# A gated cross-attention and mixture-of-experts block: another order in the first stage, split row transfers, and shared-expert products made by ScalarE and GpSimd

### What does this kernel compute?

```python
x = x + tanh(g_xattn) * attention(layernorm(x), ctx, Wq, Wkv, Wout)   # causal, 16 heads
h = layernorm(x)
scores = sigmoid(h @ gate_w.T)                 # 896 x 32
topk_idx = top4(scores + bias, within the best 2 of 4 groups)
topk_w = 2.0 * scores[topk_idx] / sum(scores[topk_idx])
out = sum_k topk_w[k] * (silu(h @ w1[e_k]) * (h @ w3[e_k])) @ w2[e_k]
shared = silu(h @ shared_gate) * (h @ shared_up) @ shared_down
x = x + tanh(g_ffn) * (out + shared)
```

### Which lines change?

The context is loaded first; the key/value weights are loaded once and doubled by ScalarE instead of by a second load; the tanh of the gates stands at the start, ahead of ScalarE's first work on data, and the table switches in the middle are gone. Two value jobs move behind the first scores. The second layer norm's statistics come in four groups (tiles 0-2, 3, 4-5, 6-7) instead of three. The row transfers are split into the 256 values, sent once normalised, and the 8 routing columns, sent once weighed; the residual goes to DRAM and back ahead of the latter. The products of the shared expert, formerly one VectorE operation each, are for three of four blocks a scaled ScalarE copy and a GpSimd product; one routing product also goes to GpSimd. The fillers on TensorE are 28 + 4 + 6 and 1 instead of 24 + 12 + 5 + 6 and 8, and the sums of parts start one turn earlier.

```diff
-STATS = [(0, 4), (4, 6), (6, 8)]
+STATS = [(0, 3), (3, 4), (4, 6), (6, 8)]
...
-        ADD_AT = [NPAIR, NPAIR + 1, NPAIR + 2, NPAIR + 2]
-        NWARM = 24
-        NWAIT = 8
+        ADD_AT = [NPAIR - 1, NPAIR, NPAIR + 1, NPAIR + 2]
+        NWARM = 28
+        NWAIT = 1
...
-        PRE = [(("wkv",), "act", 0), (("ctx",), "act", 1), (("k", 0, 0), "act", 2), (("k", 0, 1), "act", 3),
-               (("k", 1, 0), "dve", 4), (("k", 1, 1), "dve", 5), (("wq",), "act", 6), (("v", 0, 0), "act", 7),
-               (("v", 0, 1), "act", 0), (("h", 0), "dve", 1), (("h", 1), "dve", 4), (("q", 0, 0), "dve", 5),
+        PRE = [(("ctx",), "act", 1), (("wkv",), "dve", 0), (("k", 0, 0), "act", 2), (("k", 0, 1), "act", 3),
+               (("k", 1, 0), "dve", 4), (("k", 1, 1), "dve", 5), (("wq",), "act", 6), (("h", 0), "dve", 1),
+               (("h", 1), "dve", 4), (("v", 0, 0), "act", 7), (("v", 0, 1), "act", 0), (("q", 0, 0), "dve", 5),
                (("q", 0, 1), "dve", 6), (("v", 1, 0), "dve", 2), (("v", 1, 1), "act", 3), (("h", 2), "act", 4),
...
-        LATE = JOBS.index(("h", 2))
+        LATE = JOBS.index(("v", 1, 0))
... (SyncE)
             for n, (t0, t1) in enumerate(ROUTED):
                 sp.wait_ge(x1_ready, t1)
                 for two in range(2):
                     sp.dma_start(x1_v[two, :, t0:t1, :], x_sb[two * BP:two * BP + S, t0:t1, :]).then_inc(x1_out, 16)
-                if n == 1:
-                    sp.wait_ge(x1_out, 16 * 2 * len(ROUTED))
-                    sp.wait_ge(pT_done, HC * NT)
-                    sp.dma_start(x1c, x1_dram.rearrange("(t p) c -> p t c", p=P)).then_inc(x1c_in, 16)
                 sp.wait_ge(rows_h, t1)
+                for two in range(2):
+                    sp.dma_start(row_v[two, :, t0:t1, 0:H], rows[two * BP:two * BP + S, t0:t1, 0:H]).then_inc(rows_out, 16)
+            sp.wait_ge(x1_out, 16 * 2 * len(ROUTED))
+            sp.wait_ge(pT_done, HC * NT)
+            sp.dma_start(x1c, x1_dram.rearrange("(t p) c -> p t c", p=P)).then_inc(x1c_in, 16)
+            for n, (t0, t1) in enumerate(ROUTED):
                 sp.wait_ge(rows_weighed, n + 1)
-                for two in range(2):
-                    sp.dma_start(row_v[two, :, t0:t1, :], rows[two * BP:two * BP + S, t0:t1, :]).then_inc(rows_out, 16)
+                for two in range(2 - n):
+                    sp.dma_start(row_v[two, :, t0:t1, H:ROW], rows[two * BP:two * BP + S, t0:t1, H:ROW]).then_inc(rows_out, 16)
... (GpSimd)
+                    pool.tensor_tensor(etmp[:, :], EOH[0], score[:, :, :].unsqueeze(2).to_broadcast([P, MAXR, TOPK, E]),
+                                       ALU.mult).then_inc(picked, 1)
...
+                    for m in range(3):
+                        pool.wait_ge(sup_copied, m + 1)
+                        dst = sact[:, m % 2, m // 2 * HALF:(m // 2 + 1) * HALF]
+                        pool.tensor_tensor(dst, dst, attn_room[:, 0:HALF], ALU.mult).then_inc(sact_ready, 1)
... (ScalarE)
-            for two in range(2):
-                act.dma_start(wkv_sb[:, :, two, :], wkv.rearrange("(c p) l -> p c l", p=P)).then_inc(wkv_in, 16)
             ctx_v = ctx.rearrange("(t two) s c -> two s t c", two=2)
             for two in range(2):
                 act.dma_start(ctx_sb[two * BP:(two + 1) * BP, :, :], ctx_v[two, 0:BP]).then_inc(ctx_in, 16)
-            act.dma_start(wq_sb, wq.rearrange("(c p) n -> p c n", p=P)).then_inc(wq_in, 16)
+            act.dma_start(wkv_sb[:, :, 0, :], wkv.rearrange("(c p) l -> p c l", p=P)).then_inc(wkv_in, 16)
             act.dma_start(g_sb[:, 0:1], g_xattn.partition_broadcast(P)).then_inc(g_in, 16)
             act.dma_start(g_sb[:, 1:2], g_ffn.partition_broadcast(P)).then_inc(g_in, 16)
+            act.dma_start(wq_sb, wq.rearrange("(c p) n -> p c n", p=P)).then_inc(wq_in, 16)
...
+            nc.scalar.preload_act_table_set("exp_and_others")
+            act.wait_ge(g_in, 32)
+            nc.scalar.activation(tg_sb[:, :], g_sb[:, :], ACT.Tanh).then_inc(gates_done, 1)
             nc.scalar.preload_act_table_set("natural_log_exp_and_others")
+            act.wait_ge(wkv_in, 16)
+            copy(wkv_sb[:, :, 1, :], wkv_sb[:, :, 0, :]).then_inc(wkv_doubled, 1)
...
+            normalise_half(0)
             copy_mine(JOBS.index(("k", 0, 0)), JOBS.index(("k", 0, 1)))
-            normalise_half(0)
...
                 nc.scalar.activation(sact[:, m, half * HALF:(half + 1) * HALF], bank[MLP_BANKS[n][0]][:, 0:HALF], ACT.Silu).then_inc(sgate_ready, 1)
+                if n < 3:
+                    ...
+                    nc.scalar.activation(attn_room[:, 0:HALF], bank[MLP_BANKS[n][1]][:, 0:HALF], ACT.Copy,
+                                         scale=tg_sb[:, 1:2]).then_inc(sup_copied, 1)
... (VectorE)
             routing = choose(1)
-            for _ in range(6):
-                next(routing, None)
-            shared_act(0)
-            for _ in range(4):
-                next(routing, None)
-            shared_act(1)
             finish(routing)
...
             in_turns(weigh, place(1))
-            shared_act(2)
```

More of the change, by code:

```diff
@@ L233, in flamingo_block @@
         x_in = [sem("x_in0"), sem("x_in1")]
-        ctx_in, wkv_in, wq_in, wout_in = sem("ctx_in"), sem("wkv_in"), sem("wq_in"), sem("wout_in")
+        ctx_in, wkv_in, wkv_doubled, wq_in, wout_in = sem("ctx_in"), sem("wkv_in"), sem("wkv_doubled"), sem("wq_in"), sem("wout_in")
         gw_in, bias_in, g_in, sh_in = sem("gw_in"), sem("bias_in"), sem("g_in"), sem("sh_in")
@@ L258, in flamingo_block @@
         eoh_ready, pos_done, placed = sem("eoh_ready"), sem("pos_done"), sem("placed")
+        picked, sup_copied, sact3_ready = sem("picked"), sem("sup_copied"), sem("sact3_ready")
         ev_ready, split_ready, exp_read = sem("ev_ready"), sem("split_ready"), sem("exp_read")
@@ L339, in store_y @@
             eng.dma_start(out_v[:, t0:t1, :], x1c[:, t0:t1, :]).then_inc(out_done, 16)
+        row_v = token_rows[1:1 + NTOK, :].rearrange("(t two s) c -> two s t c", two=2, s=S)
         block = stack.enter_context(nc.Block())
@@ L373, in _ @@
             x1_v = x1_dram.rearrange("(t two s) c -> two s t c", two=2, s=S)
-            row_v = token_rows[1:1 + NTOK, :].rearrange("(t two s) c -> two s t c", two=2, s=S)
             for n, (t0, t1) in enumerate(ROUTED):
@@ L473, in _ @@
                 t0, t1 = ROUTED[n]
-                pool.wait_ge(eoh_ready, n + 1)
                 if n == 0:
+                    pool.wait_ge(eoh_ready, 1)
+                    pool.tensor_tensor(etmp[:, :], EOH[0], score[:, :, :].unsqueeze(2).to_broadcast([P, MAXR, TOPK, E]),
+                                       ALU.mult).then_inc(picked, 1)
                     pool.wait_ge(split_ready, 1)
+                else:
+                    for m in range(3):
+                        pool.wait_ge(sup_copied, m + 1)
+                        dst = sact[:, m % 2, m // 2 * HALF:(m // 2 + 1) * HALF]
+                        pool.tensor_tensor(dst, dst, attn_room[:, 0:HALF], ALU.mult).then_inc(sact_ready, 1)
+                    pool.wait_ge(eoh_ready, 2)
                 for t in range(t0, t1):
@@ L500, in _ @@
             pool.wait_ge(zero_row_out, 16)
-            pool.wait_ge(rows_out, 16 * 2 * len(ROUTED))
+            pool.wait_ge(rows_out, 16 * 2 * 2 * len(ROUTED))
             pool.wait_ge(tokens_ready, 1)
@@ L524, in fill_pre @@
                 if kind == "wkv":
-                    pe.wait_ge(wkv_in, 32)
+                    pe.wait_ge(wkv_doubled, 1)
                     for c in range(4):
@@ L585, in _ @@
             for n, (job, _, _) in enumerate(PRE[:LATE]):
-                if job == ("ctx",):
-                    stay_warm(12, 7)
+                if job == ("wkv",):
+                    stay_warm(4, 7)
                 if job == ("k", 0, 0):
                     pe.wait_ge(zero_tile, 2)
[L590 to L593, removed]
+                    stay_warm(6, 7)
                 if job[0] != "v":
@@ L601, in fill_late @@
                 for n in range(first, last + 1):
-                    fill_pre(n, JOBS[n])
+                    job = JOBS[n]
+                    if job[0] != "v":
+                        fill_pre(n, job)
+                    elif job[2] == 0:
+                        fill_values(n, job[1])
             def scores(t):
@@ L749, in entries, with shared_up @@
                 last.then_inc(entries_done, 1)
-            def shared_up(n):
+            def shared_up(n, parts_=(0, 1)):
                 half, m = n // 2, n % 2
@@ L763, in shared_up @@
                 if n == 3:
-                    pe.wait_ge(sact_ready, 1)
-                for dst, w in ((bank[MLP_BANKS[n][0]], shg_sb), (bank[MLP_BANKS[n][1]], shu_sb)):
+                    pe.wait_ge(sup_copied, 1)
+                for part in parts_:
+                    dst, w = bank[MLP_BANKS[n][part]], (shg_sb, shu_sb)[part]
                     for c in range(HC):
@@ L768, in shared_up @@
                                   c == 0, c == HC - 1)
```

(101 more changed lines are left out.)

### Where does the old version spend its time?

One profiled execution on the slowest core, in us unless ns is written; L12 is line 12 of the kernel. 1 busy time (PEld: TensorE's weight loads), 2 busy tenths in 40 slices (PEclk: granted clock), 3 DMA queues, 4 the chain that ended last, 5 costly groups with the idle time before them and its releaser, 6 DMA issues.

```text
span 169.7 us, 3549 instructions
## 1 busy us (share of the span) xinstructions
PE 141.2 (83%) x1283; PEld 93.9 (55%) x1283; DVE 101.2 (60%) x339; ACT 66.1 (39%) x145; POOL 56.9 (34%) x86
## 2 busy tenths in 40 slices
PE   6969799999999579788887888849939999999740
PEld 6957364677766448546554665414414446667640
DVE  0328787688888667987899951213102227338992
ACT  0429965455448646345450320314314353222100
POOL 7875415144440000250001527754764740000000
PEclk9999999999999999999999999999996999999998
DMA  5999999999999995000076123441331315970006
GB/s 129 202 270 386 379 320 300 319 310 310 301 304 310 310 325 180 4 2 0 8 216 202 53 72 96 108 112 38 83 92 40 86 46 164 421 299 2 0 0 216
DMA packets 35726, 29.77 MB, mean 175 GB/s; under 512 B 4110, under 2 KB 34098, under 8 KB 35710
## 3 DMA queue, kind: packets, MB, share of 16 engines
q1 hardware_dynamic: 31422, 25.38, 50.3%
q0 software_dynamic: 1200, 3.00, 6.7%
q10 hardware_dynamic: 3088, 1.18, 3.5%
HBM read 22.27 MB, written 7.63 MB: 176 GB/s over the span
## 4 chain that ended last, share of the span: by engine, by line
PE 53%; DVE 17%; DMA 10%; issue 9%; ACT 7%; ACTq 1%; SPq 1%; DVEq 0%
PE bank L514 43%; PE bank L517 9%; DMA attn_room<-in_ctx 5%; DMA probs_room<-x_dram 3%; DVE w_sb L1444 2%; DMA x_dram<-x_sb 2%; ACT pT_room L924 2%; DVE w_sb L1445 1%; ACT rows L928 1%; DVE onehot L1418 1%; DVE probs_room L1465 1%; ACT hT L924 1%; ACT bank L924 1%; DVE ob_lo L1436 1%; DVE st L1165 1%
## 5 line engine op out<-in xcount | busy, mean ns | idle before, releaser
L514 PE MATMUL bank<-w_sb,kroom 128*64 128x256 f32 x128 | 18.1, 404 | 6.6 <-issue 5.7
L1423 DVE TENSOR_TENSOR ctxT_room<-ctxT_room,bank 128x128 f32<-128x128 f32 x16 | 4.6, 287 | 30.9 <-ACT ctxT_room L1083 20.0
L458 POOL TENSOR_TENSOR kroom<-kT,rowmask 128x448 f32<-128x448 f32 x16 | 14.6, 933 | 15.0 <-PE bank L514 14.7
L483 POOL DMA_INDIRECT slot_room<-token_rows,token x16 | 16.4, 1023 | 9.3 <-DMA token_rows<-rows 4.7
L514 PEld LDWEIGHTS bank<-w_sb,kroom 128*64 128x64 f32 x128 | 8.6, 139 | 11.6 <-issue 9.4
L924 ACT ACTIVATE pT_room<-bank 128x512 f32<-128x512 f32 x16 | 8.7, 595 | 13.0 <-PE bank L517 12.9
L514 PE MATMUL bank<-ob_hi,onehot 128*128 128x256 f32 x49 | 12.7, 296 | 1.1 <-DVE onehot L1418 1.1
L514 PE MATMUL bank<-hT,kT 128*128 128x448 f32 x32 | 12.9, 546 | 0.0
L924 ACT ACTIVATE kroom<-bank 128x256 f32<-128x256 f32 (+1 forms) x18 | 7.2, 403 | 12.7 <-PE bank L517 6.2
L495 POOL DMA_INDIRECT parts<-kT,partrow x9 | 9.1, 1010 | 9.2 <-ACT kT L1099 7.4
L514 PE MATMUL bank<-ob_lo,onehot 128*128 128x256 f32 x49 | 12.0, 282 | 0.0
(11 more groups left out here) (158 smaller groups left out, 282.4 us busy)
## 6 DMA issues: line engine op xcount, KB each, us to landing
w_sb<-in_L_ffn_w SPq DMA_DIRECT2D x32, 256.0 KB, 5.3
w_sb<-in_L_ffn_w SPq DMA_DIRECT2D x8, 512.0 KB, 6.4
parts<-rows SPq DMA_DIRECT2D x1, 3584.0 KB, 15.5
w_sb<-parts SPq DMA_DIRECT2D x3, 1024.0 KB, 7.0
token_rows<-rows SPq DMA_DIRECT2D x4, 231.0 KB
x_dram<-x_sb SPq DMA_DIRECT2D x4, 224.0 KB
probs_room<-x_dram SPq DMA_DIRECT2D x1, 896.0 KB, 5.0
x_sb<-in_x SPq DMA_DIRECT2D x2, 256.0 KB
```

Source lines behind the costliest of these rows:

```text
L458: pool.tensor_tensor(sbv(kblk[:, t % 2, c, :], "p (b h k) -> p b h k", b=2, h=HPR), src.unsqueeze(2).to_broadcast([P, 2, HPR, S]), rowmask ...
L483: pool.indirect_dma_start(out=gathered[:, i, :], out_offset=None, in_=token_rows, in_offset=bass.IndirectOffsetOnAxis(ap=token[:, i:i + 1] ...
L514: return nc.tensor.matmul(out_, lhsT, rhs, start=start, stop=stop, **kw)
L1423: nc.vector.tensor_tensor(hid[:, i % 2, :], hid[:, i % 2, :], bank[UP_BANK][:, F:2 * F], ALU.mult).then_inc(hid_ready, 1)
```

### How fast was the old version?

| | value |
|---|---|
| median of 3 executions | 173.78 us (171.6 to 176.05) |
| the profiled execution, its own time | 171.23 us |
| its span in the trace | 169.7 us |
| mean granted TensorE clock | 0.985 of full speed |
| busy: PE / weight loads / DVE / ACT / POOL | 83% / 55% / 60% / 39% / 34% |
| chain that ended last: PE / DVE / DMA / issue / ACT | 53% / 17% / 10% / 9% / 7% |

### What was expected?

Four places on the chain that set the end: 1.56 + 1.3 + 1.65 + 1.84 = 6.4 us, counted as 5.2 because parts may land late; 173.78 - 5.2 = 168.6 us, between 165.2 and 172.6.

### What happened to the run time?

| | before | after |
|---|---|---|
| median of 10 executions | 173.97 us | 176.45 us |
| range | 170.23 to 176.05 | 175.27 to 177.93 |
| the profiled execution: time / span | 171.23 / 169.7 us | 176.18 / 174.4 us |
| mean granted TensorE clock in it | 0.985 | 0.959 |

What follows compares the result with a forecast made beforehand.

Steps and rivals of the forecast that it cites:

- the first stage brings no gain: First stage: context comes earlier, but weight doubling and second table load stand behind it; put at no gain.
- the four savings: Tiles normalised earlier 1.56, shared products off VectorE 1.3, seven fillers gone 1.65, sum of parts moved 1.84 us.
- the strongest way to a slower kernel: Kernel start: tanh makes ScalarE wait for late gates until about 12.5 us; keys 3.5 us later.
- that case: Gates late, two of four savings lost, GpSimd's products late by another 3 us: about 176.5 us.
- The value products only move within a stretch that TensorE fills: First stage: moving the value products was put at no gain.
- Normalising three tiles a turn earlier: Turn 6: ScalarE normalises four tiles in 2.08 us while TensorE waits; one stays, at 0.52, giving back 1.56.
- The shared products off VectorE: Behind the loop, expert choice for tiles 4 to 7: two products of 0.67 go to GpSimd; 1.3 us earlier.
- The residual's copy-in as a limit: Copy into the accumulators at 94.29 waited for the residual's way through DRAM; starting earlier, it drops out as limit.
- The seven fillers: Ahead of first expert pair: seven of eight filler matmuls go, worth 1.65 us if the first gather is in.
- The sum of parts one turn earlier: At the end, VectorE the chain: one sum of 1.84 us moves to a turn where TensorE is the limit.

### Why was the prediction wrong?

The prediction was 168.6 us (165.2 to 172.6), 5.2 us faster. The kernel took 176.45 us against 173.97, ratio 1.0321. Most of the error lies in one term, that the first stage brings no gain, which the sum carried as nothing gained and nothing lost. Two of the four savings failed as well.

- **Main cause of the slower kernel: the first stage loses 8.36 us, 7.35 of them by two orders of work.** The first copy of transposed probabilities, with which the attention loop runs, moved from 30.61 to 38.97. With both orders put back and the rest of the change kept, the kernel took 169.34 us, ratio 0.9734 (0.9646 to 0.9822), and the loop started at 31.62. That this time is near the forecast is partly luck: it does not hold two of the forecast's four savings.
- **First order: the tanh of the gates ahead of ScalarE's other work.** ScalarE was idle 5.85 us until the gates had landed, 8.1 us after their issue, started at 11.84, and needed a second table load of 1.28 us before it could copy anything. The keys started at 16.14 instead of 11.84. In the kernel before, this move alone delayed the loop by 4.3 us; putting the tanh back alone took the changed kernel from ratio 1.0321 to 1.0078. The prediction named this wait as the strongest way to a slower kernel and sized the keys' delay at 3.5 us (measured 4.3), but gave every slower outcome together 0.09, although its own row had the gates landing 8.2 us after issue. Nothing in the profile made them land sooner. Its 176.5 us for that case does not follow from its own terms either: 173.78 + 3.5 + 3, less the two savings that stay, is 176.8 to 177.4. The Trainium skill, "DMA: Bandwidth & Descriptors", section "Rules for kernel authors", says to issue a transfer early and wait on its semaphore late; the trace agrees with the price of the opposite, 5.85 us.
- **Second order: VectorE refines the second half's reciprocal deviations before it copies the transposed input hT.** The shortened diff does not show this hunk, and the prediction has no term for it: `copy_mine` of hT stood behind the first of the five steps of `rstd_shift` and now stands behind all five. With the tanh put back, TensorE idled 3.53 us for those copies; with the copies put first as well, 0.72 us. Putting the copies back alone took the ratio from 1.0321 to 1.0029. The steps are short, 0.15 to 0.17 us each where GpSimd is idle. With the tanh put back, four of the five took 0.80 to 0.86 us, each ending within 0.1 us of a GpSimd product of 0.93 us that ran beside it. So most of the wait is the steps standing ahead of the copies at a moment when GpSimd is busy; no run took the GpSimd products away there.
- **The clock multiplied the first.** After idling 4.0 us TensorE was granted a clock whose mean over 10 to 20 us is 0.66, so part of that time at 1.2 GHz and part at 2.4; eight key products took 3.36 us instead of 1.87. The queries of the changed kernel, behind 2.44 us of idling, ran at full clock (3.25 us). Fillers over the first wait restored the keys to 1.84 us, but the queries, now behind 3.54 us of idling, took 5.92: ratio 1.0279 (1.0094 to 1.0463), no gain that can be told from none.
- **"The value products only move within a stretch that TensorE fills" was also too kind.** From the first query product to the loop's first copy it is 12.70 us before, 14.25 after and 14.26 with both orders put back. In the last of these traces the 1.56 us lie in two places. TensorE waits 1.02 us for VectorE's copy of the queries, a time that the value products filled before, so these lengthen the stretch behind the scores by 0.86 us; and it waits 0.76 us for ScalarE's hT copies, where it waited 0.04 before. No run put the value products back.
- **Normalising three tiles a turn earlier, put at 1.56 us, was about right.** The two turns that normalise tiles 0 to 3 took 15.10 us before (from 49.29) and 13.23 after (from 57.73), 1.87 less. From the loop's start to the exponential of the second routing it is 3.0 us less, 53.05 before and 50.04 after, but 1.2 of that lies from the last turn on, where four of the eight matmuls of the second shared block now come after the second routing's instead of before; these are moved and not saved. No run isolates the term.
- **The shared products off VectorE, put at 1.3 us gained, went the other way.** From the exponential to `eoh` the stretch grew from 8.46 to 9.85 us. GpSimd's products of 1.13 us held three small VectorE operations until they ended (0.85, 0.74 and 1.14 us instead of 0.19, 0.17 and 0.23), so taking 0.67 us off VectorE twice put 2.14 back. With the products on VectorE again the stretch was 8.62 us. The Trainium skill, "SBUF — State Buffer", section "SBUF: two separate sides", has VectorE and GpSimd share one pair of ports under an exclusive lock held for a whole instruction; of VectorE's operations it names those in a two-port mode and, against a GpSimd operation that reads SBUF, those with two SBUF inputs. The near-equal ends agree with such a lock; the modes of the three operations are not in the trace.
- **The residual's copy-in as a limit was right.** Before, the accumulator copy waited 6.90 us for the DMA and TensorE 0.76 us for the copy. Now the copies start at 95.81, and the first products that need them wait for `eoh` instead and start at 100.23. The first gather also no longer waits for the rows but for the slot table: it starts 1.16 us behind the table instead of 1.68.
- **The seven fillers, put at 1.65 us, brought nothing.** The first pair did come 1.5 us nearer (5.15 late, where the slot table was 6.64 late), but the first VectorE split, nine pairs on, is 6.55 late again. From first gather to that split it is 39.75 us before, 40.18 after, 40.20 with both orders put back. That GpSimd's gathers and sends set this pace is argued, not shown.
- **The sum of parts one turn earlier, 1.84 us, held.** From the split of pair 13 to the end it is 15.7 us before and 13.84 after.

### What carries over to other kernels?

An operation that waits for a transfer belongs behind all that doesn't need it in an in-order engine's stream, however small the transfer: its landing time, not its size, is the price, and a table switch behind it is paid in the same place. Read every reordering hunk for the engine that copies out of PSUM: a few small dependent steps ahead of a copy idle TensorE for their sum, and that sum is to be read from a place where GpSimd is as busy as here (3.5 us for five steps that take 0.8 alone). Removing one idle stretch can let the clock fall at the next, so single repairs show less than both together. A product moved to GpSimd is only free where VectorE's small operations don't run beside it.

### What had not been expected of the hardware

Two 0.5 KB transfers took 7.3 and 8.1 us to land, with 128 KB of weights on the same queue ahead of them landing in 7.6. One repair of two idle stretches gave 2.5 to 2.7 us at the loop's start and both gave 7.35. With only the tanh put back the low clock moved to the stretch that was left: over 20 to 30 us the mean granted clock was 0.83, against 1.00 in the changed kernel and with both put back. With only the hT copies put back it stayed at the keys, 0.66 over 10 to 20 us. VectorE operations of 4 to 128 elements per partition took up to 1.14 us beside a GpSimd product, and 0.15 to 0.23 without one.
